# Roots on GpSimd, cosine norms in token rows, one gelu per half layer, and phases placed on one stream

**Profiler page.** The page is one execution under the profiler, slowest core; times in us unless marked ns, Lnnn a source line. Parts: engine busy times, 40 slices in busy tenths (PEclk is TensorE's granted clock), DMA queues, the critical chain, the costliest instruction groups (busy, mean ns, idle before and its releaser), DMA issues. The chain is left out here.

```text
span 5858.5 us, 71875 instructions
## 1 busy us (share of the span) xinstructions
PE 4873.0 (83%) x27966; PEld 1973.3 (34%) x27966; DVE 2998.2 (51%) x7385; ACT 2794.5 (48%) x3652; POOL 133.1 (2%) x140
## 2 busy tenths in 40 slices
PE   1588888888888879898888888888888889896685
PEld 1122323232232335444232322323223344443453
DVE  3355555555555665543655655555555655543112
ACT  1375565656556533232666565565665613132110
POOL 2000000000000000000000000000000000000311
PEclk9798889888898879878898998989889879677898
DMA  4520211202112031311111020210202131412242
GB/s 170 189 66 1 62 42 39 62 14 66 29 34 80 5 70 36 71 31 55 45 42 42 21 79 4 59 58 23 62 14 66 20 56 42 77 37 77 83 106 76
DMA packets 240183, 323.52 MB, mean 55 GB/s; under 512 B 66231, under 2 KB 219811, under 8 KB 236528
## 3 DMA queue, kind: packets, MB, share of 16 engines
q1 hardware_dynamic: 220848, 257.40, 16.4%
q10 hardware_dynamic: 12864, 52.67, 2.6%
q0 software_dynamic: 6144, 9.02, 0.8%
HBM read 186.54 MB, written 136.84 MB: 55 GB/s over the span
## 5 line engine op out<-in xcount | busy, mean ns | idle before, releaser
L1029 ACT ACTIVATE E<-PS 128x768 f32<-128x768 f32 x2592 | 2021.9, 809 | 1929.7 <-PE PS L833 1444.1
L1207 DVE TENSOR_REDUCE MX<-PS 128x1 f32<-128x384 f32 x2304 | 1204.4, 550 | 1031.8 <-PE PS L864 1026.0
L847 PE MATMUL PS<-E,VV 128*32 128x384 f32 x10368 | 1242.9, 552 | 5.4 <-ACT E L1029 4.9
L864 PE MATMUL PS<-AK,AQ 64*128 64x384 f16 x2880 | 815.9, 372 | 195.3 <-DVE MX L1204 46.5
L833 PE MATMUL PS<-AQ,AK 64*128 64x384 f16 x2880 | 518.7, 359 | 105.8 <-ACT E L1029 81.4
L833 PE MATMUL PS<-CLR 64*128 64x384 f16 x2304 | 412.8, 359 | 214.6 <-ACT E L1029 188.4
L833 PEld LDWEIGHTS PS<-AQ,AK 64*128 64x128 f16 x2880 | 138.7, 95 | 847.0 <-ACT E L1029 460.8
L1204 DVE TENSOR_REDUCE MX<-PS 128x3 f32<-128x384 f32 x576 | 301.7, 552 | 232.9 <-PE PS L871 166.0
L927 PE MATMUL PS<-XT,Wqkcv 96*96 96x384 f32 x816 | 380.3, 560 | 39.2 <-DVE MX L1207 32.8
L847 PEld LDWEIGHTS PS<-E,VV 128*32 128x32 f32 x10368 | 218.1, 113 | 475.5 <-issue 455.3
L833 PEld LDWEIGHTS PS<-CLR 64*128 64x128 f16 x2304 | 111.3, 95 | 783.0 <-ACT E L1029 472.9
(11 more groups left out here) (197 smaller groups left out, 4622.8 us busy)
## 6 DMA issues: line engine op xcount, KB each, us to landing
scratch_PDI<-PARTS SPq DMA_DIRECT2D x220, 288.0 KB, 3.3
CLR<-scratch_PDI SPq DMA_DIRECT2D x136, 192.0 KB, 3.8
scratch_XD<-DW ACTq DMA_DIRECT2D x12, 1914.0 KB, 30.3
DW<-scratch_XD SPq DMA_DIRECT2D x32, 576.0 KB, 6.6
AK<-scratch_PDI SPq DMA_DIRECT2D x80, 192.0 KB, 3.4
AQ<-scratch_PDI SPq DMA_DIRECT2D x80, 192.0 KB, 3.7
CLR<-scratch_PDI SPq DMA_DIRECT2D x136, 96.0 KB, 2.7
w<-in_W SPq DMA_DIRECT2D x16, 768.0 KB, 5.6
```

What stands on the lines that cost most here:

```text
L847: last = v.eng.matmul(PS[32 * j:32 * j + 32, AVB, 0:HALF], VV[:, v.attn, kt, (g * G + j) * (DH + 1):(g * G + j) * (DH + 1) + 32], half_of( ...
L864: last = v.eng.matmul(out, AQ[rows(par), pair, qt * P:(qt + 1) * P], AK[rows(par), pair, half * HALF:(half + 1) * HALF], start=True, stop= ...
L1029: v.inc(v.eng.activation(halves(exp_tile(u)), src, ACT.Exp, bias=bias, scale=scale), "e_act")
L1207: v.inc(dve.tensor_reduce(MX[:, half, h * NT + qt:h * NT + qt + 1], src, AX.X, ALU.max), "max_dve")
```

**Timings so far.**

- time before, median of 3 (lowest, highest): 5842.21 us (5825.86, 5869.68)
- the profiled execution's own time: 5860.37 us
- its span in the profile: 5858.5 us
- its mean granted TensorE clock: 0.864
- busy: TensorE / VectorE / ScalarE / GpSimd: 83% / 51% / 48% / 2%

**Task.**

```python
def layer_norm(x, g, b):
    mu = x.mean(-1, keepdims=True)
    var = ((x - mu) ** 2).mean(-1, keepdims=True)
    return (x - mu) * jax.lax.rsqrt(var + LN_EPS) * g + b
for i in range(L):
    q, k, v, c = (heads(x @ W[i] + b[i]) for W, b in ((Wq, bq), (Wk, bk), (Wv, bv), (Wc, bc)))
    cn = jnp.linalg.norm(c, axis=-1, keepdims=True)
    s1 = 1.0 - jnp.einsum('bhld,bhrd->bhlr', c, c) / (cn * jnp.swapaxes(cn, -1, -2)) + eye
    s2 = jnp.einsum('bhld,bhrd->bhlr', q, k) * scale
    p = 0.5 * jax.nn.softmax(s1, axis=-1) + 0.5 * jax.nn.softmax(s2, axis=-1)
    ctx = jnp.einsum('bhlr,bhrd->bhld', p, v)
    attn_out = layer_norm(ctx @ Wo[i] + bo[i] + x, g1[i], b1[i])
    h = jax.nn.gelu(attn_out @ Wi[i] + bi[i], approximate=False)
    x = layer_norm(h @ Wo2[i] + bo2[i] + attn_out, g2[i], b2[i])
```

**Patch.** Four parts. (1) The roots of the norms (`ln_r`) and of the cosine heads (`cr`) are taken on GpSimd: a first guess from the bits of the number, then three Newton steps. (2) The cosine projection is taken with tokens in rows (`cn`), squared on GpSimd (`cs`), summed per head on VectorE (`cd`), scaled on GpSimd (`cm`), and transposed back (`ct`), where ScalarE writes the high half and VectorE the low half; the block product (`nm`), the logarithm and exponential over it, and the three VectorE passes of a `c` split are gone. (3) The second half's hidden values lie in PARTS, so both gelus stand together behind both halves' products; the products with the values due just before them (`av`) are moved behind the first gelu in the order (`held`). (4) All phases are placed on one stream: the steps of a phase that come after its last unit run beside the first steps of the next. Semaphore counts are absolute, and GpSimd has a program in the layers. The diff, cut to its core:

```diff
 def post_items(s, rest):
     for half in range(2):
-        for m in range(NM):
+        for m in range(NM if half == 0 else NM - 2):
             for c in range(2):
                 yield item(0.64, "f1", m, half, c)
-        yield from (gap(1.5), item(0, "ge", half), gap(4))
-        for tiles in (((0, 1), (2,)), ((3,), (4, 5)))[half]:
-            for k in range(3 * len(tiles)):
-                yield item(0.64, "f2", half, tiles, k)
+    yield from (gap(1), item(0, "ge", 0))
+    for m in (NM - 2, NM - 1):
+        for c in range(2):
+            yield item(0, "f1", m, 1, c)
+    yield item(0, "ge", 1)
+    for n, (half, tiles) in enumerate(((0, (0, 1)), (0, (2,)), (1, (3,)), (1, (4, 5)))):
+        for k in range(3 * len(tiles)):
+            yield item(0 if n == 0 and k < 4 else 0.64, "f2", half, tiles, k)
...
 def pre_items(s, n, loads, first):
     yield from transpose_items("X", n)
-    yield from product("c", 0)
-    yield from product("c", 1)
-    yield from product("q", 0)
-    for m in range(2):
-        for half in range(2):
-            yield item(0.64, "nm", m, half)
-    for m in range(2):
-        yield from (item(0, "ne", m), gap(0.6))
-    yield from split("q", 0)
-    yield from split("c", 0)
-    yield from product("k", 0)
-    yield from split("c", 1)
...
+    for t in range(NT):
+        yield item(0.64, "cn", t, n)
+        if t % 2:
+            yield item(0, "cs", t // 2)
+            if t > 1:
+                yield item(0, "cd", t // 2 - 1)
+    yield from (gap(2), item(0, "cd", 2), item(0, "cr"))
+    for pair in range(3):
+        yield item(0, "cm", pair)
+    yield from product_items("q", 0, n)
+    yield from product_items("q", 1, n)
+    yield from split_items("q", 0)
+    yield from product_items("k", 0, n)
+    yield from split_items("q", 1)
     for m in range(2):
         for half in range(2):
+            yield from (item(0.33, "ct", m, half), gap(0.5))
+        if m == 0:
+            yield item(0, "store", "c", 0)
+            if loads:
+                yield item(0, "ldc", 0)
+            yield from split_items("k", 0)
+            yield from product_items("k", 1, n)
...
+    def ordered(self):
+            for n in range(max(len(steps), max(place) + 1)):
+                step = [(i, *event) for event in (steps[n] if n < len(steps) else ())]
+                if any(event[1] == "unit" for event in step):
+                    behind = n + 1
+                elif not steps or n < DENSE_END[phase.kind]:
+                    early[at + n] = late.pop(at + n, []) + early[at + n]
+                early[at + n] += [event for event in step if event[1] not in ("av", "evac")] + place[n]
+                late[at + n] += [event for event in step if event[1] in ("av", "evac")]
+            at += behind if steps else max(place) + 1
+        order = [event for n in range(max(max(early), max(late)) + 1) for event in early[n] + late[n]]
+        for k in [k for k, event in enumerate(order) if event[1:3] == ("ge", 0)]:
+            order = self.held(order, k)
+        return order
+
+    @staticmethod
+    def held(order, k):
+        units = [event[2] for event in order[max(k - 60, 0):k] if event[1] == "unit"]
+        avs = [n for n in range(max(k - 60, 0), k) if order[n][1] == "av"]
+        avs = [n for n in avs if units and order[n][2] >= units[-1] // 2 - 3]
+        if not avs or any(event[1] == "unit" and event[2] == 0 for event in order[avs[0]:k]):
+            return order
+        moved = [event for event in order[avs[0]:k] if event[1] in ("av", "evac", "norm")]
+        stay = [event for event in order[avs[0]:k + 1] if event[1] not in ("av", "evac", "norm")]
+        return order[:avs[0]] + stay + moved + order[k + 1:]
...
-                elif event == "ln_r":
-                    v.inc(act.activation(SD[:], MV[:, :, 1], ACT.Ln, bias=EPS[:, eps:eps + 1]), "lnl_act")
-                    v.wait_ge("lnl_act", nln)
-                    v.inc(act.activation(SD[:], SD[:], ACT.Exp, scale=-0.5), "lnr_act")
...
+        def newton_rsqrt(v, y, n, times, last):
+            pool = v.eng
+            guess, t = (NEWTON[:, k].rearrange("p a b -> p (a b)")[:, 0:n.shape[1]] for k in (1, 2))
+            v.link(pool.tensor_scalar(guess.bitcast(I32), n.bitcast(I32), -0.5, 1597463007.0, ALU.mult, ALU.add),
+                   "pool_step")
+            for k in range(3):
+                v.link(pool.tensor_tensor(t, guess, guess, ALU.mult), "pool_step")
+                v.link(pool.tensor_tensor(t, t, n, ALU.mult), "pool_step")
+                v.link(pool.tensor_scalar(t, t, -0.5, 1.5, ALU.mult, ALU.add), "pool_step")
+                ins = pool.tensor_tensor(guess if k < 2 or times != 1.0 else y, guess, t, ALU.mult)
+                if k < 2 or times != 1.0:
+                    v.link(ins, "pool_step")
+            if times != 1.0:
+                ins = pool.tensor_scalar(y, guess, times, None, ALU.mult)
+            last(ins)
+
+        def pool_event(v, event, x):
+            if event == "ln_r":
+                v.wait_ge("lnv_dve", state["ln"])
+                v.link(pool.tensor_scalar(n, MV[:, :, 1], (1e-5, 1e-12)[eps], None, ALU.add), "pool_step")
+                newton_rsqrt(v, SD[:], n, 1.0, lambda ins: v.inc(ins, "lnr_pool"))
+            elif event == "cs":
+                v.inc(pool.tensor_tensor(SQT[:, ts, :], T2[:, ts, :], T2[:, ts, :], ALU.mult), "cs_pool")
+            elif event == "cr":
+                newton_rsqrt(v, flat(3), NORM2[:].rearrange("p a b -> p (a b)"), SPREAD, lambda ins: v.link(ins, "pool_step"))
+            elif event == "cm":
+                v.inc(pool.tensor_tensor(c, c, by, ALU.mult), "cm_pool")
```

More of the change, by code:

```diff
@@ L114, in transpose_items, with load_items @@
     yield gap(1.5)
+def load_items(tail):
+    for g in range(NG):
+        yield item(0, "ldq", g)
+        if tail and g < 2:
+            yield item(0, "win", g)
+    yield gap(3)
 def post_items(s, rest):
@@ L139, in post_items, with product_items, split_items @@
         yield item(0, "w_rest")
+def product_items(o, m, n):
+    for half in range(2):
+        for c in range(2):
+            yield item(0.64, "cf", o, m, half, c, n)
+def split_items(o, m):
+    for piece in range(3 if o == "q" else 2):
+        yield from (item(0, "split", o, m, piece), gap(0.7))
+    yield item(0, "store", o, m)
 def pre_items(s, n, loads, first):
     yield from transpose_items("X", n)
-    def product(o, m):
-        for half in range(2):
[L147 to L153, removed]
-    yield from product("c", 0)
-    yield from product("c", 1)
-    yield from product("q", 0)
+    for t in range(NT):
[12 more added lines that the diff above has]
+    yield from split_items("q", 1)
     for m in range(2):
         for half in range(2):
-            yield item(0.64, "nm", m, half)
-    for m in range(2):
-        yield from (item(0, "ne", m), gap(0.6))
-    yield from split("q", 0)
-    yield from split("c", 0)
-    yield from product("k", 0)
-    yield from split("c", 1)
[L167 to L175, removed]
+            yield from (item(0.33, "ct", m, half), gap(0.5))
[5 more added lines that the diff above has]
+            yield from product_items("k", 1, n)
+    yield item(0, "store", "c", 1)
     if loads:
@@ L178, in pre_items @@
         yield item(0, "ldc", 2)
+    yield from split_items("k", 1)
+    for t in range(NT):
+        yield item(0.64, "vp", t, n)
     if first:
@@ L209, in tail_pre_items @@
     yield from transpose_items("A1", n + 1)
[L211 to L225, removed]
+    yield from product_items("q", 0, n + 1)
+    yield from product_items("q", 1, n + 1)
+    yield from split_items("q", 0)
+    yield from product_items("k", 0, n + 1)
+    yield from split_items("q", 1)
     for t in range(NT):
@@ L229, in tail_pre_items @@
         if t == 0:
-            yield from split("k", 0)
-            yield from product("k", 1)
+            yield from split_items("k", 0)
+            yield from product_items("k", 1, n + 1)
         if t == 2:
-            yield from split("k", 1)
+            yield from split_items("k", 1)
     yield item(0, "bs")
@@ L337 @@
     read: tuple
[L340 to L366, removed]
@@ new lines, with all_phases @@
+SLOT = {"P": (None, 0), "A0": (0, 1), "B": (1, 0), "A": (0, 1), "B3": (1, 0), "AT": (0, 1), "BT": (1, 0), "Z": (None, 1)}
+NLOOP = L - 1
+@dataclass(frozen=True)
+class Phase:
+    kind: str
+    rest: int = None
+    first: int = None
+    batch: int = None
+    out: int = None
+def all_phases():
+    yield Phase("P", batch=0)
+    for p in range(B // 2):
+        yield Phase("A0", first=1, batch=2 * p + 1, out=2 * p)
+        for l in range(NLOOP):
+            yield Phase("B")
+            yield Phase("A", rest=l + 1, first=l + 2)
+        yield Phase("B3", batch=2 * p)
+        yield Phase("AT", rest=L, batch=2 * p + 1)
+        yield Phase("BT", batch=2 * p + 2, out=2 * p + 1)
+    yield Phase("Z", out=B)
@@ L367, in __init__ @@
+PHASES = list(all_phases())
+class Stream:
```

(221 more changed lines are left out.)

967 lines of the change are left out of this document (389 added, 578 removed).

**After the run.** Faster: a run takes 3.9% less time than it did.

The changed kernel takes 5615.74 us (median of 4 runs, 5595.34 to 5622.24) beside 5838.59 us for the kernel before on the same chip: ratio 0.9605, 95% interval 0.9558 to 0.9651. The profiled execution has a span of 5620.4 us at a mean granted TensorE clock of 0.890, against 5858.5 us at 0.864.

The account below looks back on a forecast made before the run. The prediction took TensorE to set the time in the layer stages, its longest wait being for ScalarE's exponentials. Its sum was 5842 - 180 - 45 - 25 + 30 = 5622 us; it predicted 5625 us, range 5460 to 5770.

Parts of the forecast that it names:

- Table loads ahead of exponentials are the path; the norms' loads are most of it: In the layers, ScalarE table loads cause most of TensorE's 269.7 us wait for exponentials; removing loads takes 180 us off.
- The GpSimd term: At each norm's root, VectorE stands in order behind GpSimd's serial chain of 14 instructions: 30 us added, an estimate.
- The prediction's rival: At each of 54 roots VectorE stands 8 us longer, stopping TensorE: about 6020 us; slower by over 1% had chance 0.05.
- The clock: TensorE's granted clock, about 0.88 in the layers, could fall as TensorE idles less and give back some; no size given.
- The products' term: TensorE's own work in the cosine projection: net -58 us, of which 45 counted, since weight loads grow.
- The borders' term: At 20 phases, overlapped borders remove a drain of one to two microseconds each: -25 us.
- The held-back products: At the gelus, the one remaining switch per half layer, two gelus and two loads, lies beside these products; no separate size.

**Why the prediction was right in time and wrong in its main reason.**

The measured time was 5615.7 us; 5625 us was forecast. The main cause of the outcome is that TensorE has fewer long stops beside ScalarE's slow work and keeps its clock better. Of the 238 us by which the span is shorter, some 153 us are mainly products of which both kernels run equally many, now at a higher clock (1.2 GHz was granted for 1235.0 us instead of 1593.9), 62 us are smaller products, and 23 us are idle time. The gelus standing together, with dense products placed under them, are the largest single lever seen: with them apart again in the changed kernel it took 5801.2 us, 186 us more. The cosine projection in token rows is the other: with the other three parts taken out it gave 153 us against the kernel before. The roots on GpSimd, forecast as a gain, are a loss of 100 us: with the roots back on ScalarE the kernel took 5515.8 us.

**"Table loads ahead of exponentials are the path; the norms' loads are most of it" fell.** The prediction counted the table loads of the norms and of the returns to exponentials, and took 180 us of TensorE's 269.7 us wait for exponentials off the path. The wait did fall, to 41.5 us. But TensorE's idle time fell by only 23 us, from 985.5 to 962.9 us, because the products made for the score maxima wait 178.7 us for VectorE where they waited 44.3 us, and other waits for it grew too. Nor is the wait made of 202 stops of one load's length, as the prediction took from its mean of 1.3 us. In the kernel before, 28 stops at the gelus, each with a load on either side, are 132.0 us of it (the longest 4.9 us). Another 24, of about 2.6 us, stand beside the roots of norms, 63.4 us. The other 150 are under 2 us. So the norms' loads were not free there, but the roots did not have to move to be rid of their stops: with the cosine projection in token rows and the roots still on ScalarE, no stop of over 2 us for an exponential was left beside a root. In the changed kernel, putting the 142 loads of the roots back brought 14 stops of about 2.3 us; it cost 55 us of wait for exponentials in all and returned 104 us of wait for maxima.

**The GpSimd term was too small.** 30 us were added as an estimate, to be more than paid by the loads saved. Measured beside ScalarE's roots, with their loads, the chain costs 100 us net. It is 3.9 us long (14 instructions of 6 elements a lane, 0.20 us each and 0.08 us between). On ScalarE the root with both its loads is 3.1 us, but the first load runs while VectorE still works on the variance: from the variance to the root the median is 1.86 us on ScalarE and 3.98 us on GpSimd. VectorE waits in order behind it with maxima due, the three ring banks are full, and TensorE stops, 3.28 us at the first norm of a half layer and 4.3 us at the second. With one Newton step in place of three, 1.74 us from variance to root, the kernel took 5501.2 us, 115 us less. The prediction's rival, a kernel slower by VectorE standing behind each of the 54 roots, had this mechanism, but priced it at 8 us each; VectorE's waits for roots rose by some 90 us in all, 1.7 us each. The Trainium skill, "GPSIMD Engine Reference", section 3.1, lists the dispatch of a GpSimd instruction, two software hops, as a term of its own beside the elements. The trace fits a term that does not grow with the elements, with 0.20 us for 6 elements and 0.95 us for 384; the hops themselves show in no row.

**The clock went the other way, and no term of the sum stood for it.** The prediction said that the clock might fall from 0.88 as TensorE idles less. It rose, 0.864 to 0.890 over the span, and in a middle half layer from 0.89 to 0.93. The same half layer before and after (us of the stretch, then busy time and instructions of TensorE, weight loads, VectorE, ScalarE and GpSimd, then granted clock, DMA share, GB/s):

```profile
896.00:1141.40 245.40, 214.19 (x1314) 72.94 (x1310) 137.33 (x325) 149.41 (x192) 0.00 (x0) 0.89 0.14 37
```

```profile
870.50:1098.00 227.50, 199.61 (x1322) 73.61 (x1322) 137.96 (x326) 127.28 (x166) 15.22 (x48) 0.93 0.14 40
```

Of the 17.9 us that the half layer lost, 14.6 us is busy time. At both stops looked at closely the lower level, 1.2 GHz, set in: after the 4.76 us at a gelu of the kernel before and after the 3.28 us at a norm of the changed one, 0.5 of full speed was granted for another 6 to 10 us. So such a stop is paid twice, in idle time and in slower products behind it. The gelus apart show it: of the span that they add, 41 us is idle time and 135 us is the same products taking longer. The Trainium skill, "TensorE: Matmul & The Clock Gate", section "HAM oscillation — how this bites in real kernels", tells of a kernel whose every tile starts at the lower clock after a wait; the trace agrees at these two stops. Long stops are not all that the lower level follows: of its 141 stretches in the kernel before, about half begin with no stop of over 2 us just ahead. One of 13.7 us begins at 1068.4 us beside the logarithm of the head sums, behind a stop of 1.38 us. What set in those stretches was not tried.

**The products' term held.** The smaller cosine products were forecast at 58 us, of which 45 were counted; the rows show 62 us less. **The borders' term held in sign and roughly in size:** 25 us were forecast, without a row, for phases that overlap; with the overlap taken out 33 us were lost, good only to some 30 us either way. **The held-back products did nothing that the times show:** with the products with the values left ahead of the gelus the kernel took 5618.2 us. Dense products, 2.75 and 3.42 us of them, stand under the gelus, and TensorE's stop there is 0.68 us, or 0.85 us with nothing held back.

So the time came out right by luck, from errors that cancelled: the roots on GpSimd, meant to be a large part of the gain, cost 100 us, and the gelus and the token rows were worth far more than their loads.

**What to carry to other kernels.**

Price a stop of TensorE as the idle time plus the slower work behind it, and look at how a row's total is made up before its mean: here 28 of 202 stops were half of the wait. When a long switch of ScalarE can't be avoided, put the switches together and put products that need no ScalarE result right behind them in TensorE's order. A serial chain of tiny instructions moved to an idle engine is no gain if an in-order engine with other work due waits for its end: count the time from the operand to the result on either engine, without what can run ahead of the operand, against what the buffers between the engines cover.

**What the runs showed of the hardware.**

A table load is 1.283 us on every row read here, and load and ACTIVATE stand back to back: exponential to 954.91, load at 954.92, gelu at 956.22. The Trainium skill, "ScalarE: Activation LUTs", section "What ACT_TABLE_LOAD costs", has the same 1283 ns a load and a drain of about 1380 ns with every switch; no such drain shows in these timelines, where the whole switch costs 1.3 us, and the measurement decides. The same page, section "Table sets: the hidden batching unit", has a logarithm followed by an exponential share one load; here each norm's root, a logarithm and an exponential right behind it, has two loads (54 and 54 in the kernel before), so this program's loads did not use such a set there, and here too the measurement decides. A GpSimd instruction of 6 elements a lane takes 0.20 us (the first of a chain 0.24 us), one of 72 elements 0.26 to 0.40 us, a two-input one of 384 elements 0.83 to 0.95 us; the add of two tiles of that size on VectorE takes 0.55 us.
